# Second FFN product of a transformer layer: shared accumulator prefixes copied from PSUM bank to PSUM bank by ScalarE

## What was changed

Bank names below are those of the diff; `ptr[0]` and `ptr[1]` are two further PSUM banks that earlier stages use for transposes. A visit now runs its 7 products in the order X, V, Y, X, Z, Y, Z, where V is one of the `ptr` banks. After the first product ScalarE copies bank X to bank Y and TensorE goes on accumulating in both; after the third it copies Y to Z; after the fifth it copies Z to a tile in SBUF (`u3t`), and TensorE accumulates on. So each bank ends as a finished result, and VectorE has 5 reads in a visit: V into `qa`, X into C11, `u3t` into C22, Y into C12 and Z into C21. The last visit of a tile adds `qa` to two accumulators. The output stores stay on ScalarE's queue, now between the copies of the visits. The weight sums of VectorE come ahead of its accumulator adds, and the scratch of GpSimd's DMA rings is halved.

```diff
-DMA_SCRATCH = 16384
+DMA_SCRATCH = 8192
+OUT_AT = {}
+for _x in sorted(F2_T1, key=lambda x: F2_T1[x]):
+    OUT_AT.setdefault(min(F2_T1[_x] + 1, NU2 - 1), []).append(_x)
+    u3t = [at(f"u3t{j}", [128, 512], F32, 212992 + 2048 * j) for j in range(2)]
+        def f2_bank(u, which):
+            if which == "V":
+                return ptr[u % 2][:, :].bitcast(F32)
+            return bank(u, which)
+
         def f2_prod(tn, u, which, first, lblk, bblk, last):
             op, t8, p0, nk = F2U[u]
             ins = None
             for k in range(nk):
                 ins = tn.matmul(
-                    bank(u, which), alhs(u, lblk, k),
+                    f2_bank(u, which), alhs(u, lblk, k),
                     w1blk(p0 + k, bblk),
-                    start=(first and k == 0), stop=(k == nk - 1),
-                    skip_group_check=not first)
+                    start=(first and k == 0), stop=(last and k == nk - 1),
+                    skip_group_check=True)
             ins.then_inc(fs["sF2P"], 1)
 
         def f2_unit(tn, u):
...
             if u >= 2:
-                tn.wait_ge(fs["sF2E"], 7 * (u - 2) + 4)
+                tn.wait_ge(fs["sF2E"], 5 * (u - 2) + 2)
             else:
                 tn.wait_ge(fs["sF1A"], 5 * (NU1 - 2 + u) + 2)
+                tn.wait_ge(fs["sXeD"], 16)
+                tn.wait_ge(fs["sXeA"], 16)
             f2_prod(tn, u, "X", True, A11, B11, False)
+            f2_prod(tn, u, "V", True, S1, T1, True)
+            tn.wait_ge(fs["sAS"], 2 * (u + 1))
+            tn.wait_ge(fs["sFork"], 3 * u + 1)
+            f2_prod(tn, u, "Y", False, S2, T2, False)
+            f2_prod(tn, u, "X", False, A12, B21, True)
+            tn.wait_ge(fs["sFork"], 3 * u + 2)
+            f2_prod(tn, u, "Z", False, S3, T3, False)
+            f2_prod(tn, u, "Y", False, S4, B22, True)
+            tn.wait_ge(fs["sFork"], 3 * u + 3)
+            f2_prod(tn, u, "Z", False, A22, T4, True)
+
+        def f2_forks(sc, u):
+            n, e = 7 * u, 5 * (u - 2)
+            if u < 2:
+                sc.wait_ge(fs["sF1E"], 5 * (NU1 - 2 + u) + 5)
+            else:
+                sc.wait_ge(fs["sF2E"], e + 4)
+            sc.wait_ge(fs["sF2P"], n + 1)
+            sc.copy(f2_bank(u, "Y"), f2_bank(u, "X")).then_inc(fs["sFork"], 1)
             if u >= 2:
-                tn.wait_ge(fs["sF2E"], 7 * (u - 2) + 7)
-            else:
-                tn.wait_ge(fs["sF1E"], 5 * (NU1 - 2 + u) + 5)
-            tn.wait_ge(fs["sAS"], 2 * (u + 1))
-            f2_prod(tn, u, "Y", True, S2, T2, False)
-            f2_prod(tn, u, "Z", True, S3, T3, False)
-            tn.wait_ge(fs["sF2E"], 7 * u + 1)
-            f2_prod(tn, u, "X", False, A12, B21, True)
-            tn.wait_ge(fs["sF2E"], 7 * u + 2)
-            f2_prod(tn, u, "Y", False, S1, T1, False)
-            tn.wait_ge(fs["sF2E"], 7 * u + 3)
-            f2_prod(tn, u, "Z", False, A22, T4, True)
-            tn.wait_ge(fs["sF2E"], 7 * u + 5)
-            f2_prod(tn, u, "Y", False, S4, B22, True)
+                sc.wait_ge(fs["sF2E"], e + 5)
+            sc.wait_ge(fs["sF2P"], n + 3)
+            sc.copy(f2_bank(u, "Z"), f2_bank(u, "Y")).then_inc(fs["sFork"], 1)
+            sc.wait_ge(fs["sF2P"], n + 5)
+            sc.copy(u3t[u % 2][:], f2_bank(u, "Z")).then_inc(fs["sFork"], 1)
...
@@ f2_evac @@
-                v.tensor_copy(q, bank(u, "X")).then_inc(fs["sF2E"], 1)
+                v.tensor_copy(q, f2_bank(u, "V")).then_inc(fs["sF2E"], 1)
                 v.wait_ge(fs["sB1L"], 16 * (op + 1))
             else:
+                v.tensor_add(q, q, f2_bank(u, "V")).then_inc(fs["sF2E"], 1)
                 if u == Y_NEXT[op, t8]:
                     v.wait_ge(sY[t8], 16 * (op + 1))
-                v.tensor_add(q, q, bank(u, "X")).then_inc(fs["sF2E"], 1)
-            for i, (pe, acc, bk) in enumerate((
-                    (2, C21, "Y"), (3, C22, "Z"), (4, C11, "X"),
-                    (5, C22, "Y"), (6, C21, "Z"), (7, C12, "Y"))):
-                v.wait_ge(fs["sF2P"], n + pe)
-                if i in (3, 4):
-                    v.wait_ge(fs["sF2E"], n + i)
+            for pos in W1S_MID.get(u, ()):
+                f2_wsum(v, pos)
+            for pe, acc, bk in ((4, C11, "X"), (5, C22, "U3"), (6, C12, "Y"),
+                                (7, C21, "Z")):
                 c = eacc(t8, acc)
-                if first and i in (0, 1, 2, 5):
+                if bk == "U3":
+                    v.wait_ge(fs["sFork"], 3 * u + 3)
+                    src = u3t[u % 2][:]
+                else:
+                    v.wait_ge(fs["sF2P"], n + pe)
+                    src = f2_bank(u, bk)
+                if first:
                     h = 512 * (acc % 2)
-                    v.tensor_add(c, b1t[:, h:h + 512], bank(u, bk)
+                    v.tensor_add(c, b1t[:, h:h + 512], src
                                  ).then_inc(fs["sF2E"], 1)
                 else:
-                    v.tensor_add(c, c, bank(u, bk)).then_inc(fs["sF2E"], 1)
-                if i == 2:
-                    for pos in W1S_MID.get(u, ()):
-                        f2_wsum(v, pos)
-                if i == 4 and u + 1 < NU2:
+                    v.tensor_add(c, c, src).then_inc(fs["sF2E"], 1)
+                if bk == "X" and u + 1 < NU2:
                     f2_asum(v, u + 1)
             if last:
-                v.wait_ge(fs["sF2E"], n + 7)
-                for acc in (C12, C21, C22):
+                v.wait_ge(fs["sF2E"], 5 * u + 5)
+                for acc in (C12, C22):
                     c = eacc(t8, acc)
                     v.tensor_add(c, c, q).then_inc(fs["sFin"], 1)
...
@@ ScalarE @@
-                for op, t8 in sorted(F2_ORD, key=lambda x: F2_ORD[x]):
-                    store_o(sc, op, t8)
+                for u in range(NU2):
+                    f2_forks(sc, u)
+                    for op, t8 in OUT_AT.get(u, ()):
+                        store_o(sc, op, t8)
```

More of the change, by code:

```diff
@@ L289, in build_nc @@
             "sF1A", "sGsum", "sGst0", "sGst1", "sAS", "sW1S", "sF2P",
-            "sF2E", "sB1L", "sFin")}
+            "sF2E", "sFork", "sB1L", "sFin")}
         def sems(name, n):
@@ L764, in store_o @@
         def store_o(s, op, t8):
-            s.wait_ge(fs["sFin"], 3 * (F2_ORD[op, t8] + 1))
+            s.wait_ge(fs["sFin"], 2 * (F2_ORD[op, t8] + 1))
             s.dma_start(
@@ L965, in f2_evac @@
             q = qa[t8][:]
-            v.wait_ge(fs["sF2P"], n + 1)
+            v.wait_ge(fs["sF2P"], n + 2)
             if first:
@@ L972, in f2_evac @@
                 else:
-                    v.wait_ge(fs["sFin"], 3 * (F2_ORD[0, t8] + 1))
+                    v.wait_ge(fs["sFin"], 2 * (F2_ORD[0, t8] + 1))
                     v.wait_ge(sOut[t8], 16)
-                v.tensor_copy(q, bank(u, "X")).then_inc(fs["sF2E"], 1)
+                v.tensor_copy(q, f2_bank(u, "V")).then_inc(fs["sF2E"], 1)
                 v.wait_ge(fs["sB1L"], 16 * (op + 1))
             else:
+                v.tensor_add(q, q, f2_bank(u, "V")).then_inc(fs["sF2E"], 1)
@@ L1062, in _ @@
                     if u == 10:
-                        s.wait_ge(fs["sF2E"], 7 * 8)
+                        s.wait_ge(fs["sF2E"], 5 * 8)
                         load_b1(s, 1)
@@ L1137, in _ @@
                     for op, t8 in Y_ADD.get(u, ()):
-                        g.wait_ge(fs["sF2E"], 7 * u)
+                        g.wait_ge(fs["sF2E"], 5 * u)
                         add_y(g, op, t8)
```

## What the kernel has to compute

```python
# x: (2, 8192, 2048)
x = x + attn(layernorm(x), Wq, Wk, Wv, Wo)          # window attention, 16 heads of 128
# FFN
X = layernorm(x).reshape(-1, 2048).astype(float16)
D = X.astype(float32) @ W0.T + bias0                # 2048 -> 8192
D = gelu(D).astype(float16)
E = D.astype(float32) @ W1.T + bias1                # 8192 -> 2048
x = x + E.astype(float16).reshape(x.shape)
```

## Baseline

| | before |
|---|---|
| timed runs, us | 3183.64 and 3434.81, median 3309.23 |
| profiled execution, us | 2950.98 |
| its span, slowest core, us | 2949.4 |
| spans of the 8 cores, us | 2929.6 to 2949.4 |
| PE busy | 2832.2 us, 96% |
| VectorE busy | 1700.7 us, 58% |
| ScalarE busy | 847.1 us, 29% |
| last chain of waits | PE 88%, DMA 5%, VectorE 3%, issue 2%, ScalarE 1% |

### Profiler output for the unedited kernel

The page is one execution under the profiler, slowest core; times in us unless marked ns, Lnnn a source line. Parts: engine busy times, 40 slices in busy tenths (PEclk is TensorE's granted clock), DMA queues, the critical chain, the costliest instruction groups (busy, mean ns, idle before and its releaser), DMA issues.

```text
span 2949.4 us, 48004 instructions; the slowest of 8 cores (2929.6 to 2949.4 us)
## 1 busy us (share of the span) xinstructions
PE 2832.2 (96%) x16704; PEld 1498.7 (51%) x16704; DVE 1700.7 (58%) x3349; ACT 847.1 (29%) x1558; POOL 154.3 (5%) x273
## 2 busy tenths in 40 slices
PE   4899999999999999999999999999999999999998
PEld 3566666666666665444444444444444444444443
DVE  4655555555555565545565555565566567765566
ACT  4655544444444443223322222222200000000000
POOL 1010000000000000000000000000000000000000
PEclk9999999999999999999999999999999999999999
DMA  9461313223131566577666666777468667976564
GB/s 232 135 105 39 71 28 69 42 60 72 26 72 34 113 177 230 211 214 169 149 144 143 144 143 145 147 164 166 124 160 209 155 170 189 229 176 169 158 171 158
DMA packets 120957, 406.17 MB, mean 138 GB/s; under 512 B 11924, under 2 KB 52884, under 8 KB 99732
## 3 DMA queue, kind: packets, MB, share of 16 engines
q0 software_dynamic: 40528, 177.23, 31.9%
q1 hardware_dynamic: 75844, 209.10, 22.1%
q10 hardware_dynamic: 4352, 16.78, 1.8%
HBM read 426.13 MB, written 92.27 MB: 176 GB/s over the span
## 4 chain that ended last, share of the span: by engine, by line
PE 88%; DMA 5%; DVE 3%; issue 2%; ACT 1%; SPq 0%; DVEq 0%; ACTq 0%; POOL 0%; POOLq 0%
PE pk L799 26%; PE pk L838 24%; PE pk L370 15%; PE pk L362 8%; PE pk L392 7%; PE pk L454 2%; PE ptr L432 2%; DMA es<-er 2%; PE pk L415 1%; DMA l2b<-l_sp 1%; DMA xb<-x_ctx 1%; PE pk L418 1%; DMA w1s<-w_l 1%; DVE eb L993 1%; DVE stats L545 1%
## 5 line engine op out<-in xcount | busy, mean ns | idle before, releaser
L838 PE MATMUL pk<-w1s,aq 128*128 128x512 f16 x2560 | 584.5, 382 | 7.6 <-DVE eb L990 6.9
L799 PE MATMUL pk<-xop,w0r 128*128 128x512 f16 x2048 | 473.6, 379 | 0.0
L838 PEld LDWEIGHTS pk<-w1s,aq 128*128 128x128 f16 x2560 | 251.8, 99 | 316.2 <-issue 19.7
L799 PE MATMUL pk<-xop,w0s 128*128 128x512 f16 x1536 | 364.4, 380 | 3.3 <-DVE w0s L905 3.3
L993 DVE TENSOR_TENSOR eb<-eb,pk 128x512 f32<-128x512 f32 x368 | 250.1, 685 | 197.9 <-PE pk L838 197.2
L799 PEld LDWEIGHTS pk<-xop,w0r 128*128 128x128 f16 x2048 | 200.2, 98 | 240.2 <-issue 0.8
L838 PE MATMUL pk<-w1s,as 128*128 128x512 f16 x1024 | 248.8, 384 | 27.8 <-DVE eb L993 27.8
L513 ACT ACTIVATE pb<-pk,sm 128x512 f16<-128x512 f32 x256 | 175.9, 687 | 277.9 <-DVE sm L598 273.2
L799 PEld LDWEIGHTS pk<-xop,w0s 128*128 128x128 f16 x1536 | 150.5, 98 | 185.5 <-issue 5.1
L392 PE MATMUL pk<-wo,oT 128*128 128x512 f16 x1024 | 230.2, 382 | 4.8 <-DVE yb L626 4.8
L598 DVE TENSOR_REDUCE sm<-pk 128x1 f32<-128x512 f32 x256 | 177.1, 692 | 27.4 <-DVE pk L593 1.4
(11 more groups left out here) (98 smaller groups left out, 3225.2 us busy)
## 6 DMA issues: line engine op xcount, KB each, us to landing
w0r<-w_l POOLq DMA_DIRECT2D x64, 1024.0 KB, 12.4
aq<-g_sp SPq DMA_DIRECT2D x40, 1280.0 KB, 7.7
g_sp<-gst SPq DMA_DIRECT2D x64, 640.0 KB, 4.1
w1s<-w_l POOLq DMA_DIRECT2D x64, 512.0 KB, 10.0
aq<-g_sp SPq DMA_DIRECT2D x32, 960.0 KB, 6.3
es<-er SPq DMA_DIRECT2D x144, 128.0 KB, 2.3
xb<-x_ctx POOLq DMA_DIRECT2D x17, 1024.0 KB, 7.4
yb<-x_ctx SPq DMA_DIRECT2D x16, 1024.0 KB, 6.9
```

The costliest lines, as they stand in the source:

```text
L799: ins = tn.matmul(bank(u, which), lhs[:, k, :], xblk(tp, rhs_blk)[:, k * 512:(k + 1) * 512], start=(first and k == 0), stop=(k == 7), skip ...
L838: ins = tn.matmul(bank(u, which), alhs(u, lblk, k), w1blk(p0 + k, bblk), start=(first and k == 0), stop=(k == nk - 1), skip_group_check=no ...
```

## A guess before measuring

The prediction took TensorE's pace to bound the stage, VectorE close behind. Gains of 26 and 9 us less 3 us for new waits made 32 us, 1.1%, taking the 3309 us median to 3273 us, range 2920 to 3400 us.

## On the chip

Change in run time: -1.2%.

| | after |
|---|---|
| timed runs, us | 2915.0 to 3413.08, median 2920.04 |
| the kernel before, timed beside it, us | 2951.92 to 3437.81, median 3041.36 |
| ratio after to before | 0.9881, 95% interval 0.9867 to 0.9895 |
| profiled execution, us | 2915.9 |
| its span, slowest core, us | 2914.4 |

In a part of the executions of either kernel the cores of one die run at a lower granted clock and the time is several per cent longer; the medians mix those in, the ratio does not, and it is 1.2% less, about 35 us of 2954.

The account below looks back on a forecast made before the run.

Parts of the forecast that it names:

- The level of the time: Whole kernel: 1.1% off the 3309 us median of two timed runs gives 3273 us, range 2920 to 3400 us.
- TensorE no longer waits for VectorE within a visit: In the stage, TensorE waits only for banks read two visits back and next sums; three quarters of idle goes, 26 us.
- 3 us allowed for new waits: In the stage, an allowance of 3 us set against the gain, with each ScalarE copy hidden.
- The stage runs about 54 us above TensorE's pace: Stage 825 us against 771 us of matmuls: 35.4 us idle, some 18 us slow pace, half of which goes, 9 us.
- Behind such a stop the pace is lower: In the stage, matmuls slow after a stop: behind 6.93 us, 12 matmuls took 5.28 us instead of 2.6.
- Two VectorE operations fewer in each visit: Over 72 visits, two operations of 0.69 us go, about 99 us of VectorE time, off the path except in stops.
- The copies are hidden: In each visit, three ScalarE copies finish at 1.08 us, inside the shortest product's 1.29 us, 0.2 us to spare.
- The rival: ScalarE's PSUM-to-PSUM copy takes some 2 us: TensorE waits 207 us, time 3480 us; slower by over 2% given 0.08.

## Afterwards

### Why the difference was forecast right and the time wrong

The main cause of the measured outcome, 1.2% less (ratio 0.9881, interval 0.9867 to 0.9895): TensorE no longer waits for VectorE to read a bank within a visit. In the kernel before, four of a visit's seven products accumulate in a bank that VectorE must first have read, and VectorE makes weight sums between those reads, 1.6 us for each weight position and up to three positions in a visit. So a VectorE that is busy for 525.6 of the stage's 825 us stopped TensorE for 35.4 us in all on the slowest core: 27.8 us behind weight sums, 6.9 us behind VectorE's wait for the bias load, 0.7 us in small stops. With the prefixes copied by ScalarE, TensorE goes on while VectorE catches up. With a single wait of that kind put back into the kernel after, the stops of the slowest core were 34.8 us again and the ratio was 0.9948.

Step by step:

- **The level of the time: this step failed.** The forecast took the median of the two timed runs, 3309 us, as the level and came to 3273 us, with 2920 to 3400 us as range. The median measured is 2920.04 us, at the very edge; the profiled execution, 2915.9 us, and five of the eleven timed runs lie below it. The better level was in the profile of before: its execution took 2951 us, with its cores at a granted clock of 0.990 to 0.994, and five of the ten timed runs of that kernel later took 2952 to 2956 us. 1.1% less than 2951 is 2918 us. A median of two runs that are 251 us apart is no level.
- **TensorE no longer waits for VectorE within a visit, and three quarters of the 35.4 us of stops go, 26 us.** The mechanism was right, the size too small: of the old stops, all ended by VectorE's reads, none is left.
- **3 us allowed for new waits, for banks and the next sums.** Too small: the new waits are 13.4 us, all for the next visit's activation sums. Stops fell by 35.4 - 13.4 = 22.0 us where 26 - 3 = 23 were forecast, so two terms that were each some 10 us too small cancelled. That was luck. The change put the weight sums ahead of the activation sums, and asked for weights so early that VectorE waited 37.6 us for landings. With the weight sums moved behind the activation sums the ratio was 0.9842 (interval 0.9813 to 0.9870) and the stops 6.8 us: the order of VectorE's work that came with the change cost about 0.4 points of ratio.
- **The stage runs about 54 us above TensorE's pace, and what is not stops, 18 us, is half pace behind stops, of which half goes, 9 us.** Half right. The matmuls at low pace took 12.0 us more than at full pace in the kernel before and not 18, and 2.9 us in the kernel after: 9 us less, but three quarters and not half. Busy time fell by 12.2 us, as fewer stops also mean fewer matmuls whose 0.379 us are counted in full.
- **Behind such a stop the pace is lower.** Right for the long ones. On the slowest core before, the stops of 3.55, 4.71 and 6.93 us were each followed by matmuls at 0.42 us apiece, twice the 0.215 us of an undisturbed product; that is the lower of the clock's two levels, 1.2 GHz and not 2.4. Behind the stops of 0.48 and 2.69 us the pace did not fall. So a stop can cost more than its length. The Trainium skill (TensorE: Matmul & The Clock Gate, "What's actually happening") lists two states of the array's clock, 1.2 GHz when idle and 2.4 GHz when busy. The trace agrees in so far as six matmuls around these stops took 1.29 or about 2.5 us, and only products in which the clock changed lay between.
- **Two VectorE operations fewer in each visit are worth nothing but for those stops.** Right, and more so than said: with two copies of 0.69 us put back into every visit, 98.9 us in all, the ratio was 0.9886 (interval 0.9864 to 0.9909), the same as without them.
- **The copies are hidden.** Right: they take 570 ns from PSUM to PSUM and 586 ns to SBUF, where 585 were assumed, they begin 0.25 us behind the next product's start, where 0.34 were assumed, and no stop of TensorE is ended by ScalarE. The rival, copies of 2 us and a time of 3480 us, did not come about.
- **Not seen ahead: what stood in VectorE's queue at the stops.** The forecast said that VectorE's reads ended them and did not ask why they were late. Moving the weight sums alone, in the kernel before, gives little: ratio 0.9990 (interval 0.9974 to 1.0007) right behind the first read, and 0.9968 (interval 0.9952 to 0.9984) behind the activation sums. Halving the DMA scratch alone gave 1.0013 (interval 0.9998 to 1.0028).

What is not settled: why VectorE's early sums find weights not yet landed in some visits (a median landing of 9.7 to 12.2 us in these runs, with no clear link to the scratch), and why some stops of 2.2 to 3 us are followed by half pace and others are not.

### What to carry to other kernels

Where two engines hand a buffer back and forth, ask how long the slower one's queue can get at its worst visit, not how busy it is on average: here a VectorE busy for 64% of the stage was enough for 35 us of stops, and an idle third engine that forks the partial sum took them away for 1.7 us of its own time a visit. Put work that may wait for a DMA behind everything that the critical engine waits for: here that was worth about another 0.4%. On seeding PSUM in this way, the Trainium skill (PSUM — Partial Sum Buffer, "The four PSUM rules") says that a ScalarE write leaves the written-bits alone, and that a matmul that does not start a group adds onto such data only where an earlier matmul has set the bit; here banks Y and Z had been written by matmuls of the first FFN product, and no run shows the other case.

### What the runs showed of the hardware that was not expected

In the kernel after, ScalarE began its copy 0.25 us after the next product's first matmul, where VectorE's read began 0.34 us after it: the hand-over to ScalarE was the quicker one by 0.09 us. And the price of a stop is not read from its length alone. On the slowest core before, a stop of 3.55 us was followed by half pace and stops of 2.69 us were not; but with the weight sums moved behind the activation sums a stop of 2.23 us was followed by eight matmuls in a row of 2.99 us, where 1.89 is the rule, and with VectorE's load put back one of 3.04 us was followed by half pace and one of 2.90 us was not. In the kernel before with its weight sums behind the activation sums, four stops of 2.76 and 2.77 us were each followed by it: 18 matmuls took 5.52 to 5.73 us, where 4.04 is the rule. Over the whole stage, the fall from 35.4 to 13.4 us of stops came with 9 us less of half pace.
